# Routed experts in 47 expert-sorted blocks of 128 slots

## The diff under test

- The routed stage has 47 blocks of 128 slots, sorted by expert; each expert starts a new block. Three weight lanes hold 16, 16 and 15 consecutive blocks, and blocks are taken from the lanes in turn. A lane's gather is issued for every block, but its row numbers are out of bounds where the block has the expert of the one before it in the lane, or no expert.
- The first layers of all 16 experts are cast to bfloat16 in DRAM during attention and the shared stage (12, then 2, then 2, with the shared weights between them in the same queue); lanes gather them from there. Second layers are gathered and cast from float32.
- The slot table is made by 32 products of one-hot matrices at step 18 of the shared stage, without DRAM.
- The zero fill of the output slots (15 transfers of 1 MB and 16 of 256 KB), the scatters of outputs and the spill of the shared hidden rows are gone.
- At the end two rank-1 products become one, and VectorE adds a tile's shared output before the expert rows of the tile ahead of it.

```diff
--- before.py
+++ after.py
...
+LANES = 3
+LANE_BLOCKS = 16
+NBLK = (2 * N - NE) // 128 + NE
+NSLOT = NBLK * 128
+NX = 4
+NY = 3
+MISS = 8192.0
+
...
+    return s % LANES * LANE_BLOCKS + s // LANES
+
...
+    slot_hot = hbuf[:, 0:4096].rearrange("p (c q) -> p c q", q=128)
+    block_hot = warena[:, 16384:16384 + 32 * 96].rearrange("p (c q) -> p c q", q=96)
...
+    xg = [stage[0][:, :], stage[1][:, :], s1c[:, :].bitcast(BF16), s1a[:, :].bitcast(BF16)]
...
+    W13 = [warena[:, 8192:16384], fmA[:, 0:8192], warena[:, 0:8192]]
+    W2 = [warena[:, 16384:20480], fmA[:, 8192:12288], fmA[:, 12288:16384]]
+    SW2 = warena[:, 0:8192]
...
+        def cast_ahead(x):
+            e.dma_start(out=pieces(w13_bf[x * 128:(x + 1) * 128, :]), in_=pieces(W["w13"][x * 128:(x + 1) * 128, :])
+                        ).then_inc(landed("ahead"), 16)
...
+        for x in range(0, 12):
+            cast_ahead(x)
         e.wait_ge(*pe.of("pv", 11))
         cast_shared(0)
+        for x in range(12, 14):
+            cast_ahead(x)
         e.wait_ge(*pe.of("pv", NTT - 1))
         cast_shared(1)
-        cast_output(0)
...
+        for x in range(14, NE):
+            cast_ahead(x)
...
+        def gather_hidden(s):
+            b, lane = block_of(s), s % LANES
+            e.indirect_dma_start(out=W13[lane], out_offset=None, in_=w13_bf,
+                                 in_offset=bass.IndirectOffsetOnAxis(ap=widx[:, b:b + 1], axis=0),
+                                 bounds_check=lim, oob_is_err=False).then_inc(landed(f"w13_{lane}"), 16)
+
+        def gather_output(s):
+            b, lane = block_of(s), s % LANES
+            e.indirect_dma_start(out=W2[lane], out_offset=None, in_=W["w2"],
+                                 in_offset=bass.IndirectOffsetOnAxis(ap=widx[:, b:b + 1], axis=0),
+                                 bounds_check=lim, oob_is_err=False).then_inc(landed(f"w2_{lane}"), 16)
...
         gather_x(0)
...
         gather_x(1)
...
+        e.wait_ge(*dve.of("widx"))
+        e.wait_ge(landed("ahead"), 16 * NE)
+        e.wait_ge(*pe.of("sh3", 0, 3, 3))
         gather_hidden(0)
         gather_output(0)
...
+        e.wait_ge(*pe.of("bsel"))
+        e.memset(xg[2], 0.0).then_inc(*pool.tick("xz", 2))
+        e.memset(xg[3], 0.0).then_inc(*pool.tick("xz", 3))
+        e.wait_ge(*pool.last())
         gather_x(2)
...
+        gather_x(3)
+        e.wait_ge(*pe.of("sh3", 1, 1, 3))
+        gather_hidden(1)
+        e.wait_ge(*pe.of("sh3", 1, 2, 3))
+        gather_output(1)
+        e.wait_ge(*pe.of("sh3", 1, 3, 3))
+        gather_hidden(2)
+        gather_output(2)
+        e.wait_ge(*pe.of("btr", 0))
+        gather_x(4)
+        for s in range(NBLK):
+            if s + 5 < NBLK:
+                e.wait_ge(*pe.of("btr", s + 1))
+                gather_x(s + 5)
+            if s + LANES < NBLK:
+                e.wait_ge(*pe.of("bh", s, 1))
+                gather_hidden(s + LANES)
+            if 1 <= s and s - 1 + LANES < NBLK:
+                e.wait_ge(*pe.of("by", s - 1))
+                gather_output(s - 1 + LANES)
+            if s == NBLK - 3:
+                e.wait_ge(*pe.of("bh", s, 1))
                 e.dma_start(out=pieces(SW2), in_=pieces(W["sw2"])).then_inc(landed("sw2"), 16)
...
-        for x in range(NE):
-            e.dma_start(out=y_dr[384 * x + SB: 384 * (x + 1), :], in_=zero_d.partition_broadcast(384 - SB)
-                        ).then_inc(landed("yzero"), 16)
-        for i in range(NOV):
-            at = OVER + i * TB
-            e.dma_start(out=y_dr[at: at + TB, :], in_=zero_d.partition_broadcast(TB)).then_inc(landed("yzero"), 16)
...
-        e.wait_ge(landed("slots"), 16 * 2 * NTT)
-        e.wait_ge(landed("ln2s0"), LN2_STORES[0])
-        e.dma_start(out=slot_rows, in_=slot_dr.rearrange("(a b) o -> a (b o)", b=128)
-                    ).then_inc(landed("slot_rows"), 16)
-        e.wait_ge(*dve.of("shm", 15))
-        e.dma_start(out=hs_dr[0], in_=fmB[:, 0:8192]).then_inc(landed("hs0"), 16)
-        e.wait_ge(*dve.of("shm", 31))
-        e.dma_start(out=hs_dr[1], in_=fmB[:, 8192:16384]).then_inc(landed("hs1"), 16)
...
+        for s in range(NBLK):
+            b = block_of(s)
+            e.wait_ge(*dve.of("yev", s))
+            e.dma_start(out=y_dr[b * 128:(b + 1) * 128, :], in_=ybuf[s % NY]).then_inc(landed(f"yst{s % NY}"), 16)
...
-                    if j == 28:
-                        e.wait_ge(*dve.of("rpos"))
-                        e.wait_ge(landed("slot_rows"), 16)
-                        e.transpose(psF[:, 0:NTILE], slot_rows, idf[0:NTILE, 0:NTILE]
-                                    ).then_inc(*pe.tick("slT"))
-                        e.wait_ge(*dve.of("onehot"))
+                    if j == 18:
+                        e.wait_ge(*dve.of("hots"))
+                        for c in range(2 * NTT):
+                            m = e.matmul(psF[:, 0:96], slot_hot[:, c, :], block_hot[:, c, :],
+                                         start=c == 0, stop=c == 2 * NTT - 1)
+                        m.then_inc(*pe.tick("slT"))
...
+        def block_hidden(s, w):
+            w13, bank = W13[s % LANES], hidden_bank(s, w)
+            if w == 0:
+                e.wait_ge(landed(f"w13_{s % LANES}"), 16 * (s // LANES + 1))
+                e.wait_ge(*act.of("xtev", s))
+                if s >= 2:
+                    e.wait_ge(*dve.of("hm", s - 2, 3))
+            elif s >= 1:
+                e.wait_ge(*act.of("bsi", s - 1, 3))
+            for fc in range(4):
+                m = group(bank[:, fc * 128:(fc + 1) * 128],
+                          [(w13[:, w * 4096 + dc * 512 + fc * 128: w * 4096 + dc * 512 + (fc + 1) * 128],
+                            xT[s % 2][:, dc * 128:(dc + 1) * 128]) for dc in range(NDC)])
+            m.then_inc(*pe.tick("bh", s, w))
+
+        def block_out(s):
+            w2 = W2[s % LANES]
+            pc, pd = ybanks(s)
+            e.wait_ge(landed(f"w2_{s % LANES}"), 16 * (s // LANES + 1))
+            e.wait_ge(*dve.of("hm", s, 3))
+            if s >= 2:
+                e.wait_ge(*dve.of("yev", s - 2))
+            group2(pc[:, :], pd[:, :], [hT[s % 2][:, fc * 128:(fc + 1) * 128] for fc in range(4)],
                    [w2[:, fc * 1024: fc * 1024 + 512] for fc in range(4)],
                    [w2[:, fc * 1024 + 512:(fc + 1) * 1024] for fc in range(4)]
...
+                   ).then_inc(*pe.tick("by", s))
...
+        for s in range(NBLK + 1):
+            if s < NBLK:
+                block_hidden(s, 0)
+                if s + 1 < NBLK:
+                    block_transpose(s + 1)
+                else:
+                    turn_gates(0)
+                block_hidden(s, 1)
...
+            e.tensor_tensor(exsame, excol, exprev, ALU.is_equal).then_inc(*dve.tick("exsame"))
+            e.tensor_scalar(exrow, excol, 128.0, rc["p"], ALU.mult, ALU.add).then_inc(*dve.tick("exrow"))
+            after_own()
+            e.tensor_tensor(exsame, exsame, rc["again"][:, 0:NBLK], ALU.mult).then_inc(*dve.tick("exagain"))
+            after_own()
+            e.scalar_tensor_tensor(widx, exsame, MISS, exrow, ALU.mult, ALU.add).then_inc(*dve.tick("widx"))
...
+            hot = block_hot[:, :, 0:48]
+            e.tensor_tensor(hot, blk_f.unsqueeze(2).broadcast_to([128, 32, 48]),
+                            rc["jj"].unsqueeze(1).broadcast_to([128, 32, 48]), ALU.is_equal
+                            ).then_inc(*dve.tick("hotb"))
...
+            e.tensor_tensor(block_hot[:, :, 48:96], hot, rc["tile"].unsqueeze(2).broadcast_to([128, 32, 48]),
+                            ALU.mult).then_inc(*dve.tick("hott"))
...
+            e.tensor_scalar(hot, hot, rc["p1"], None, ALU.mult).then_inc(*dve.tick("hotp"))
...
+            for q in range(4):
+                e.tensor_tensor(slot_hot[:, q * 8:(q + 1) * 8, :],
+                                lo_f[:, q * 8:(q + 1) * 8].unsqueeze(2).broadcast_to([128, 8, 128]),
+                                rc["iota"].unsqueeze(1).broadcast_to([128, 8, 128]), ALU.is_equal
+                                ).then_inc(*(dve.tick("hots") if q == 3 else dve.tick("hotq", q)))
...
-            if j == 28:
+            if j == 19:
                 e.wait_ge(*pe.of("slT"))
...
+                e.tensor_scalar(tabm, tabs[:, 0:48], 0.5, MISS, ALU.is_lt, ALU.mult).then_inc(*dve.tick("tabm"))
...
+                e.scalar_tensor_tensor(gidx, tabw, -1.0, tabm, ALU.add, ALU.add).then_inc(*dve.tick("gidx"))
...
```

More of the change, by code:

```diff
@@ L57, with block_of @@
 }
[L64 to L72, removed]
+LANES = 3
[5 more added lines that the diff above has]
+MISS = 8192.0
+def block_of(s):
+    return s % LANES * LANE_BLOCKS + s // LANES
+assert sorted(block_of(s) for s in range(NBLK)) == list(range(NBLK))
 ROUTE_ROW = [
     ("rev", [16.0 - x for x in range(NE)]),
[L77 to L80, removed]
+    ("thr", [128.0 * j for j in range(16)]),
+    ("jj", [float(j) for j in range(48)]),
     ("one", [1.0] * NE),
-    ("slot0", [float(128 * t) for t in range(NTILE)]),
```

(178 more changed lines are left out.)

301 lines of the change are left out of this document (66 added, 235 removed).

## The program it belongs to

```python
x = x + attention(layernorm(x))          # per sequence, unchanged by the diff
xf = layernorm(x).reshape(-1, 1024)
logits = xf @ gate_w.T                   # 16 experts
_, topk_idx = top_k(logits + expert_bias, 2)
topk_w = sigmoid scores of the two, scaled to sum 1
gatew = (one_hot(topk_idx, 16) * topk_w[..., None]).sum(1)
for e in range(16):                      # w1, w3: 512 x 1024; w2: 1024 x 512
    h = silu(xf @ w1[e].T + b1[e]) * (xf @ w3[e].T + b3[e])
    y = y + gatew[:, e:e + 1] * (h @ w2[e].T + b2[e])
hs = silu(xf @ sw1.T + sb1) * (xf @ sw3.T + sb3)     # shared expert, width 1024
y = y + hs @ sw2.T + sb2
x = x + y
```

## The kernel as it stood

| what | us |
|---|---|
| time, median of 3 runs (1071.81 to 1075.56) | 1072.18 |
| span of the profiled execution, slowest core (the cores: 1020.9 to 1077.1) | 1077.1 |
| TensorE busy in it | 886.9 (82%) |
| VectorE / ScalarE / GpSimd busy | 436.3 / 281.4 / 246.7 |
| waits on gathered overflow weights, in the chain that ended last | 24% of the span |
| one cast of 4 MB float32 to 2 MB in SBUF (shared first layer), issue to landing | 17.3 |
| one store of 512 KB of expert outputs, issue to landing | 9.0 |
| one gather of overflow weights, issue to landing | 12.3 |

### One profiled run, no edit

One profiled execution on the slowest core, in us unless ns is written; L12 is line 12 of the kernel. 1 busy time (PEld: TensorE's weight loads), 2 busy tenths in 40 slices (PEclk: granted clock), 3 DMA queues, 4 the chain that ended last, 5 costly groups with the idle time before them and its releaser, 6 DMA issues.

```text
span 1077.1 us, 15518 instructions; the slowest of 8 cores (1020.9 to 1077.1 us)
## 1 busy us (share of the span) xinstructions
PE 886.9 (82%) x5509; PEld 484.5 (45%) x5509; DVE 436.3 (41%) x751; ACT 281.4 (26%) x470; POOL 246.7 (23%) x254
## 2 busy tenths in 40 slices
PE   0648999968999729957988889998898998893997
PEld 0323333334544304435655556565565665551332
DVE  4755534464547202212422333333333333332687
ACT  1564233534332101122322222222222222220000
POOL 0000000000000640272323233233233323213351
PEclk9868999988999959988988999999999999996999
DMA  8999999998553006088767885777787677857797
GB/s 265 178 140 105 104 107 98 99 109 152 100 101 76 4 6 152 21 176 185 121 135 160 187 179 113 149 150 163 175 186 153 118 143 161 172 129 281 252 324 284
DMA packets 45572, 159.16 MB, mean 148 GB/s; under 512 B 17321, under 2 KB 17655, under 8 KB 40251
## 3 DMA queue, kind: packets, MB, share of 16 engines
q0 software_dynamic: 25424, 86.10, 42.6%
q1 hardware_dynamic: 15403, 57.40, 27.2%
q10 hardware_dynamic: 4672, 14.68, 3.8%
HBM read 285.53 MB, written 73.46 MB: 333 GB/s over the span
## 4 chain that ended last, share of the span: by engine, by line
PE 50%; DMA 32%; issue 6%; DVE 4%; another core or an unknown queue 4%; POOL 3%; ACT 1%; SPq 0%; DVEq 0%; ACTq 0%; POOLq 0%
DMA fmB<-w,hbuf 24%; PE psB L647 5%; PE psA L647 5%; PE psC L659 4%; PE psD L660 4%; DMA warena<-woT 4%; PE psF L659 4%; PE psH L660 3%; PE psG L647 3%; DMA xres<-x_in 3%; PE psD L647 2%; PE psH L647 2%; PE psF L795 2%; PE psC L835 2%
## 5 line engine op out<-in xcount | busy, mean ns | idle before, releaser
L481 POOL DMA_INDIRECT y_dr<-warena,hbuf x30 | 30.5, 1017 | 164.6 <-DVE warena L1525 152.6
L437 POOL DMA_DIRECT2D warena<-sw x2 | 1.1, 527 | 270.7 <-PE psE L666 270.7
L1524 DVE COPY warena<-psC 128x512 f32<-128x512 f32 (+1 forms) x39 | 26.9, 690 | 85.5 <-PE psD L660 85.5
L1524 DVE COPY warena<-psF 128x512 f32<-128x512 f32 (+1 forms) x39 | 26.9, 690 | 82.9 <-PE psH L660 82.9
L462 POOL DMA_INDIRECT stage<-ln_dr,hbuf x32 | 32.2, 1007 | 118.7 <-PE psE L666 113.2
L666 PE MATMUL psE<-idbf,stage 128*128 128x128 bf16 x368 | 30.6, 231 | 33.1 <-DVE stage L1232 31.9
L647 PE MATMUL psG<-fmB 128*128 128x256 bf16 x320 | 42.3, 276 | 14.6 <-DMA fmB<-w,hbuf 14.6
L1162 ACT COPY hbuf<-psE 128x1024 bf16<-128x1024 bf16 (+1 forms) x48 | 41.7, 870 | 42.2 <-PE psE L666 42.2
L659 PE MATMUL psC<-fmB 128*128 128x512 bf16 x60 | 27.5, 458 | 25.5 <-DMA fmB<-w,hbuf 25.5
L560 POOL DMA_INDIRECT fmA<-y_dr,hbuf x32 | 36.8, 1151 | 50.7 <-DVE xres L1559 38.1
L659 PE MATMUL psF<-fmB 128*128 128x512 bf16 x60 | 27.6, 460 | 23.9 <-DMA fmB<-w,hbuf 23.9
(11 more groups left out here) (408 smaller groups left out, 2089.6 us busy)
## 6 DMA issues: line engine op xcount, KB each, us to landing
warena<-w POOLq DMA_DIRECT2D x8, 2048.0 KB
fmA<-w POOLq DMA_DIRECT2D x8, 2048.0 KB
y_dr<-warena SPq DMA_DIRECT2D x32, 512.0 KB, 9.0
y_dr<-c_zero SPq DMA_DIRECT2D x15, 1024.0 KB, 72.3
warena<-w POOLq DMA_DIRECT2D x8, 1024.0 KB
fmA<-w POOLq DMA_DIRECT2D x8, 1024.0 KB, 13.2
out<-xres ACTq DMA_DIRECT2D x16, 512.0 KB
warena<-sw POOLq DMA_DIRECT2D x3, 2048.0 KB, 17.3
```

The lines of the kernel that those rows point to most:

```text
L481: e.indirect_dma_start(out=y_dr, out_offset=bass.IndirectOffsetOnAxis(ap=sidx[0:n, c:c + 1], axis=0), in_=ybuf[r][0:n, :], in_offset=None, ...
L1524: e.tensor_copy(ybuf[u % 4][0:n, 0:512], pc[0:n, :]).then_inc(*dve.tick("yev0", b, i))
```

## On the chip

The kernel now needs 10.6% less time.

| | before | changed |
|---|---|---|
| time, median | 1074.44 us | 962.34 us |
| ratio to before | 1 | 0.8936 (95% interval 0.8879 to 0.8993) |
| profiled execution, span of the slowest core | 1077.1 us | 960.8 us |
| spans of the eight cores | 1020.9 to 1077.1 us | 929.1 to 960.8 us |

The kernel takes 10.6% less time, but it lies above the range that was given: 962 us against 830 to 950. One of the five runs of the changed kernel fell in a slower state of the chip (992.27 us), and the ratio compares runs in the faster state alone.

What follows compares the result with a forecast made beforehand. The prediction took DMA bytes (about 360 us) plus stalls from bunched loads to bound the routed stage at 385 us. Sum: 1072 - 120 - 36 - 20 - 8 - 8 + 5 = 885 us, between 830 and 950.

Steps and rivals of the forecast that it cites:

- late shared weights: Shared stage: sixteen casts to DRAM, about 18 to 20 us each in the shared weights' queue, add 5 us.
- Routed stage: Stage of 47 expert blocks: 385 us, about 120 less than before.
- DMA sum: Routed stage: 77 MB of loads, output stores and token rows at 213 GB/s need about 360 us.
- TensorE sum: Routed stage: 47 blocks of products and transposes at 6.9 us each take 324 us.
- loads that bunch: Routed stage: bunched loads must land within two blocks of 6.9 us and stall TensorE, so 385 us is taken.
- Waits in the old stage: Old routed stage: TensorE waits 17.44 us in every pair of blocks for second-layer weights queued behind a 4 MB cast.
- Slot table: Wait for the slot table goes: 29.87 us plus some 9, less 3 for the products' own wait, saves 36.
- first weights: Start of the kernel: without the zero fill woT lands some 8 us earlier than its 42.01, saving 8.
- Transition: Before the routed stage: its 30 us lose 20, since lane 0 loads during the shared stage.
- Tail: End of the kernel: 83 us lose 8 with the spill and a rank-1 product.
- The strongest way to a slower kernel: Routed stage: rows out of bounds still cost their transfer, 810 us of stage, about 1310 us in all; slower 0.04.

## Afterwards

### Why the prediction was wrong

The prediction gave 885 us; the kernel took 962.34. Faster was right; the size was not. What it missed is what the sixteen casts ahead cost: they held up small stores of the second layer norm, and the routed stage started 106 us later for it.

**Main cause of the gain.** The routed stage, with the transition ahead of it and the read-back behind it, fell from 534 to 354 us. It now computes 47 x 128 = 6,016 slots instead of 16 x 320 + 15 x 256 = 8,960, and TensorE's busy time in it fell from 449.5 to 292.1 us. With nearly all weight loads taken away the stage took 287 us with TensorE busy 277, so products set most of it. It needs the skip: with a load for every block the stage took 598 us and the kernel 1218.53, slower than before. It also needs the first layers cast ahead to bfloat16: with the casts left out and the first layers gathered from float32 the stage took 449 us, so 95 of its 180 us hang on them. For the whole kernel the casts ahead brought nothing, as they cost as much ahead of the stage: without them it took 957.77 us.

**The step that failed: "I give 5 us to late shared weights" as the whole cost of sixteen casts.** The casts were priced only against the shared weights in their own queue. In the trace the shared weights were not what TensorE waited for. The second layer norm's stores of 128 KB, issued by SyncE and ScalarE, landed 81 us after issue (median) instead of 13, and VectorE, with seven buffers, waited 121.5 us for them. Without the casts the stores landed in 2.3 us and the routed stage started at 413 us; with them it started at 519: a term of +106 where +5 stood.

It is the backlog, not the bytes. With one cast in flight at a time, the same bytes in the same order, the stores landed in 12.2 us (median) and the kernel took 900.97 us, although a 41.6 us wait for the first shared weights came in place of the waits for stores. With seven casts moved behind the layer norm it took 920.11 us. The Trainium skill says on its page "DMA: Bandwidth & Descriptors", section "Issuing engines are not separate DMA queues", that transfers started by different engines run on the same 16 DMA engines and interleave; by that the stores share engines with the casts, and the trace agrees (81 us behind the backlog). The same page of the Trainium skill, section "Queues, rings and completion order", has each engine go round the queues packet by packet. Here VectorE's waits for single stores of the layer norm were up to 16.9 us, near the estimated 18.6 us of a whole cast, and the routing's wait for the last ones was 32.5 us; no run here shows the unit of a turn.

**Routed stage: taken some 40 us too long, its limit named wrongly.** The prediction took 385 us, and 10 more for what was left of the transition, against 354. It rested on a DMA sum of about 360 us at 213 GB/s, above a TensorE sum of 324 us, and 25 us for loads that bunch. The DMA engines moved 221 GB/s at a share of 0.81, which is 273 GB/s when busy. With the first layers gathered from float32 it was 181 GB/s at 0.89, 203 when busy: such a gather reads twice what it writes. TensorE's floor was 287 us, 6.1 us for a block instead of 6.9. In the changed kernel's chain, the work that ended last followed back, 32 products of 128 columns, each with a weight load, are such a row (start, us):

```profile
541.54 1.79 PE psB L523 x32
```

That is 56 ns each, where the prediction took 0.57 us for 8, 71 ns each, from a row of weight loads. The page "TensorE: Matmul & The Clock Gate" of the Trainium skill, section "Back-to-back issue gap", gives about 81 ns for a stream of such products with their weight loads; the trace here does not agree, at 56 ns. Both sums were too high, and they come out level: the DMA engines are busy for 0.81 of 354 us, which is 287 us as well. So neither alone sets the stage, and the loads add 67 us to either where 25 were taken.

**Waits in the old stage: misread.** The prediction read a row of 17.44 us in the chain before as TensorE's wait in every pair of blocks. Such a row is a transfer's time from issue to landing, and TensorE works on another block for most of it. Its own waits for gathered weights from 460 to 994 us were 64 us, 14.6 us for the first block that needs them and at most 6.3 us each after it, while the chain gives such transfers 24% of the span (engine and tile that waited, on what, us in all, times, longest):

```profile
PE psC L659 <- DMA fmB<-w,hbuf: 25.5, 7, 6.3
PE psF L659 <- DMA fmB<-w,hbuf: 23.9, 7, 4.6
PE psG L647 <- DMA fmB<-w,hbuf: 14.6, 1, 14.6
```

No term of the sum rests on this, but it hides where the 180 us could come from: 157 are busy time of TensorE.

**Slot table and first weights: the sum right, by two misses that cancel.** Together they were to save 44 us; without the casts the routed stage started 47 us sooner (413 against 460). For the slot table 36 us were taken, from 39 us of waiting in the chain. That was VectorE's wait; TensorE's, behind it, came to 28 us, and from the layer norm's last store to the routed stage the kernel without casts took 28 us less (112 against 140). Of the slot table's wait 2.2 us are left. The first weights were to save 8 us; the output projection's weights landed 13 us sooner (29.0 against 42.01), and the layer norm's last store was issued 19 us sooner without the casts (301 against 320).

**Transition: the way right, 14 us instead of 20.** In the 30 us before the first overflow block TensorE was busy for 12.2 us; in the first 30 us of the new stage it is busy for 25.9. These 14 us are part of the 180.

**Tail: not 75 us but 88.** The prediction took 8 us off the last 83 us for the spill of the shared rows and a rank-1 product. But these 83 us begin at 994 us, where the read-back of the spilled rows had landed (17.14 us in the chain, from 976.62 on), so to leave it out could not shorten them; it is part of the 180. Before, eight gathers of expert outputs were issued during that read-back, and VectorE then waited 0.5 us for such gathers. Now the first is issued at 877 us, once the last outputs are stored, and VectorE waits 11.2 us. In the tail of the kernel before:

```profile
DVE xres L1556 <- DMA fmA<-y_dr,hbuf: 0.5, 1, 0.5
```

and of the changed kernel:

```profile
DVE xres L1454 <- DMA fmA<-y_dr,hbuf: 11.2, 8, 3.1
```

That this wait makes the tail longer is read from the traces; no run tests it.

**The strongest way to a slower kernel**, that rows out of bounds cost their transfer, did not happen: the stage moved 354 us x 221 GB/s = 78 MB (77 were predicted), and 155 MB when the skip was taken away. Such a row is still a packet, of under 512 bytes.

The terms together, on the profiled spans: 1077 before; the front without casts -47 (460 to 413); the casts there +106; the routed stage -180; the tail +5 (83 to 88): 961 us. The prediction had -44 and +5 for the front, -140 for the stage with its transition, and -8 for the tail. So the front was off by 98 us and the tail by 13 one way, and the stage by 40 the other way. That the last made up for a part of the first was luck.

### What to carry to other kernels

Work that is moved ahead to "idle" DMA time is not free if small stores that someone waits for run in that time: look for every transfer of that stretch with a reader or a buffer behind it, and try the bulk queue one transfer deep there. One wait per cast took the kernel from 962 to 901 us here, though what stood behind the casts in their own queue then came 41.6 us late. Read TensorE's waits from the view of waits, not from the length of a transfer in the chain: behind rows of 16 to 18 us TensorE waited 6.3 us at most. When blocks get smaller, weigh the columns saved against the loads that each block could trigger; here the loads had to be skipped for known weights, or 47 blocks would have been slower than 31.

### What the runs showed of the hardware

- A 128 KB store issued by SyncE or ScalarE landed in 2.3 us (median of 32) without the casts ahead, in 12.2 us beside one 2 MB cast at a time, and in 81 us beside a backlog of casts issued by GpSimd. The DMA engines' rate in that stretch was 80 GB/s in the first case and much the same in the last two, 135 and 124 GB/s.
- A gather whose rows are all out of bounds still takes GpSimd about 1 us to issue, and each of its rows is still a packet, of under 512 bytes: 24 loads skipped on one core took 75.5 MB away and left 6,144 such packets. With nearly all loads out of bounds the DMA engines' share of the routed stage fell from 0.81 to 0.42 and the rate from 221 to 131 GB/s; the time of these packets alone is not shown.
- Casts from DRAM to DRAM ran at 113 GB/s written with the engines full (an estimated 18.6 us for 2.1 MB), while the routed stage's mix without a skip ran at 259.
